# Casting the high parts of the attention weights on GpSimd in place of ScalarE, in a four-layer graph network

**Profile.** The page is one execution under the profiler, slowest core; times in us unless marked ns, Lnnn a source line. Parts: engine busy times, 40 slices in busy tenths (PEclk is TensorE's granted clock), DMA queues, the critical chain, the costliest instruction groups (busy, mean ns, idle before and its releaser), DMA issues.

```text
span 1631.3 us, 34788 instructions
## 1 busy us (share of the span) xinstructions
PE 1507.4 (92%) x11932; PEld 1259.6 (77%) x11932; DVE 1263.0 (77%) x3973; ACT 1189.2 (73%) x2765; POOL 727.8 (45%) x1607
## 2 busy tenths in 40 slices
PE   4699999999999999999999999999999999999987
PEld 3578787878878788787878878788887878878765
DVE  5588787878878788787878878787787878878763
ACT  2469596785959868596885959778595985959673
POOL 0046263453624446263453625446362544625452
PEclk9789999999999999999999999999999999999999
DMA  5000001010010100101010010100101010010000
GB/s 161 1 14 27 14 2 41 13 40 14 2 53 2 40 15 3 51 2 52 2 40 14 2 52 2 40 14 21 33 2 53 1 40 14 1 53 2 14 2 26
DMA packets 30205, 39.71 MB, mean 24 GB/s; under 512 B 2000, under 2 KB 21456, under 8 KB 30032
## 3 DMA queue, kind: packets, MB, share of 16 engines
q1 hardware_dynamic: 30032, 37.49, 7.3%
HBM read 29.10 MB, written 8.39 MB: 23 GB/s over the span
## 4 chain that ended last, share of the span: by engine, by line
PE 83%; ACT 8%; DVE 5%; issue 2%; DMA 1%; SPq 0%; POOL 0%; POOLq 0%; ACTq 0%; DVEq 0%
PE bank L381 26%; PE bank L506 13%; PE bank L517 7%; PE bank L401 7%; PE bank L499 6%; PE bank L413 6%; PE bank L420 6%; PE bank L419 6%; PE bank L528 3%; PE bank L440 3%; ACT alpha L625 2%; PE bank L460 2%; ACT scores L659 1%; DVE alpha L813 1%; DVE scores L895 1%
## 5 line engine op out<-in xcount | busy, mean ns | idle before, releaser
L729 POOL TENSOR_SCALAR scores<-scores,inverse 128x512 f32<-128x512 f32 x512 | 368.6, 726 | 150.6 <-DVE inverse L900 150.5
L895 DVE CUSTOM_DVE_ANT_0 scores<-bank,adj 128x512 f32<-128x512 f32 x512 | 339.0, 684 | 59.6 <-PE bank L499 36.4
L659 ACT ACTIVATE scores<-scores,minus_peak 128x512 f32<-128x512 f32 x512 | 376.2, 752 | 3.7 <-POOL minus_peak L724 1.7
L671 ACT COPY probs_t<-bank 128x512 f32<-128x512 f32 x512 | 285.8, 614 | 33.1 <-PE bank L506 33.1
L506 PE MATMUL bank<-ident,scores 128*128 128x128 f32 x2048 | 286.5, 275 | 6.7 <-POOL scores L729 3.5
L710 POOL TENSOR_SCALAR var_eps<-mean_var 128x1 f32<-128x1 f32 x256 | 62.2, 243 | 504.9 <-DVE mean_var L772 501.1
L506 PEld LDWEIGHTS bank<-ident,scores 128*128 128x128 f32 x2048 | 230.9, 140 | 56.9 <-issue 22.5
L575 ACT ACTIVATE ht<-bank 128x512 fp32r<-128x512 f32 x128 | 69.2, 592 | 190.8 <-PE bank L440 190.8
L724 POOL TENSOR_SCALAR minus_peak<-peak 128x1 f32<-128x1 f32 x512 | 113.3, 225 | 205.0 <-DVE peak L895 202.3
L381 PE MATMUL bank<-wg,ht 128*128 128x258 f32 (+1 forms) x768 | 163.0, 356 | 12.1 <-DVE dmax L949 11.6
L714 POOL TENSOR_TENSOR rstd<-var_eps,minus_half 128x1 f32<-128x1 f32 x256 | 152.6, 596 | 21.3
(11 more groups left out here) (126 smaller groups left out, 3205.8 us busy)
## 6 DMA issues: line engine op xcount, KB each, us to landing
adj<-in_adj_dram SPq DMA_DIRECT2D x16, 1024.0 KB, 6.1
x_raw<-in_x_dram SPq DMA_DIRECT2D x16, 512.0 KB, 3.8
out_dram<-x SPq DMA_DIRECT2D x16, 512.0 KB, 3.3
probs_t<-in_L_gnn_Wk_dram SPq DMA_DIRECT2D x4, 256.0 KB, 7.3
probs_t<-in_L_gnn_Wv_dram SPq DMA_DIRECT2D x2, 256.0 KB, 6.7
probs_t<-in_L_gnn_W_dram SPq DMA_DIRECT2D x1, 512.0 KB, 6.9
probs_t<-in_L_gnn_bk_dram SPq DMA_DIRECT2D x3, 128.0 KB, 7.9
probs_t<-in_L_gnn_aw_dram SPq DMA_DIRECT2D x1, 256.0 KB, 6.8
```

What stands on the lines that cost most here:

```text
L659: act.activation(scores[:, s, :], scores[:, s, :], ACT.Exp, bias=minus_peak[:, s:s + 1], accum_out=sums[:, s:s + 1]).then_inc(done["exp"], 1)
L671: act.copy(probs_t[:, unit % 2, head, :, half * P:(half + 1) * P], bank[b][:, :].rearrange("p (c n) -> p c n", n=P)).then_inc(done["p_copy ...
L729: pool.tensor_scalar(scores[:, s, :], scores[:, s, :], inverse[:, s:s + 1], 0.0, ALU.mult, ALU.add)\
L895: dve.tensor_tensor_reduce(scores[:, s, :], bank[b][:, :], adj[par][:, r, :], MASK_SCALE, LOWEST, ALU.mult, ALU.max, peak[:, s:s + 1]).the ...
```

**Timings so far.**

- median of 3 runs: 1632.78 us (1632.65 to 1634.37)
- the profiled execution: 1633.13 us, span 1631.3 us, mean granted TensorE clock 0.967
- busy, share of the span: TensorE 1507.4 us (92%), VectorE 1263.0 (77%), ScalarE 1189.2 (73%), GpSimd 727.8 (45%)
- the chain that ended last: TensorE 83%, ScalarE 8%, VectorE 5%, issue 2%

**Reference program.**

```python
h = jnp.maximum(_layernorm(x), 0.0)
# layer 0
Xw = X @ Wv + bv
e = leaky_relu(sj[:, None, :] + si[:, :, None] + ab[0], 0.2)
alpha_matrix = A * jnp.exp(e)
transition = alpha_matrix / (alpha_matrix.sum(-1, keepdims=True) + 1e-12)
for k in range(3):
    H = H + Xk @ Wk[k] + bk[k]
    Xk = jnp.einsum('bij,bjd->bid', transition, Xk)
x = x + relu(H)
# layer 1
A = s[..., :, None] + s[..., None, :]
A = jnp.tanh(A / 8.0) * 8.0
A = jnp.exp(jnp.where(A >= 0, A, 0.1 * A)) * A_shape
A = A / A.sum(-1, keepdims=True) * A_shape.sum(-1, keepdims=True)
x = x + A @ h @ w
# layer 2: attention, 8 heads of 32, scores times 2*adj, softmax, output projection
# layer 3: relu(concat(h, adj @ h / deg) @ W.T)
```

**Change tried.** The four casts per graph of layer 0 and the four of layer 1 are carried out by GpSimd, with its tensor copy, in place of ScalarE. They keep their places in `ORDER`, so GpSimd meets each one between the `negate`, `scale` and `x_bias` parts that it already had.

```diff
@@ -599,10 +599,6 @@
                     act.wait_ge(done["g_bias"], at("g_bias", i, g))
                     act.activation(alpha[:, i, :], row, ACT.Prelu, alpha=0.2, bias=sj[:, i:i + 1])\
                         .then_inc(done["e_pre"], 1)
-                elif name in ("a_high0", "a_high1"):
-                    product = "alpha" + name[-1]
-                    act.wait_ge(done[product], at(product, i, g))
-                    act.copy(alpha_high[:, i, :], alpha[:, i, :]).then_inc(done[name], 1)
                 elif name == "u_high":
                     act.wait_ge(done["mix1"], at("mix1", i, g))
                     act.copy(u_high[:, i, :], u[:, i, :]).then_inc(done["u_high"], 1)
@@ -713,6 +709,10 @@
                     pool.wait_ge(s_eps, eps)
                     pool.tensor_tensor(rstd[layer][:, i:i + 1], var_eps[:, layer, i:i + 1], minus_half[:, :], ALU.pow)\
                         .then_inc(done[name], 1)
+                elif name in ("a_high0", "a_high1"):
+                    product = "alpha" + name[-1]
+                    pool.wait_ge(done[product], at(product, i, g))
+                    pool.tensor_copy(alpha_high[:, i, :], alpha[:, i, :]).then_inc(done[name], 1)
                 elif name == "x_bias":
                     if g == 0 and i == 0:
                         pool.wait_ge(done["bias_sum"], 1)
```

**Outcome.** Change in run time: +4.6%.

The changed kernel takes 1708.94 us (median of 4 runs, 1708.2 to 1710.02) against 1633.08 us before (median of 4 runs; 1633.04, of 19 runs, in the experiments): 75.9 us more, a ratio of 1.0464 (95% interval 1.0446 to 1.0482). It is slower, as forecast, but by nearly three times the 27 us forecast, and outside the range.

What follows compares the result with a forecast made beforehand. TensorE, busy 92% of the span, was taken to bound the kernel. Transpose 9 delayed 1.9 us, counted as 1.7 us per graph, 16 times, gave 27 us more: 1660 us, range 1640 to 1676.

Steps and rivals of the forecast that it cites:

- TensorE bounds the kernel, and ScalarE's freed 5 us per graph shorten no wait: Whole kernel: TensorE busy 92% of the span; the 5 us of about 98 taken from ScalarE shorten no nameable wait.
- Nothing is won or lost in layer 1: Layer 1: GpSimd is idle and TensorE has 8.3 us of other matmuls ahead of the aggregation, so no change.
- The order on GpSimd holds back the transpose of tile 9: Layer 0: negates 13 to 15, x_bias 1, the fourth cast and scale 9 must follow the third cast, delaying transpose 9.
- That makes the transpose 1.9 us later: Layer 0: GpSimd's instructions after alpha, summed, start transpose 9 at 614.35 in place of 612.42, 1.9 us later.
- Almost none of it comes back: After transpose 9 TensorE is busy without a gap through the hops, so 1.7 us per graph is taken as lost.

**Why the forecast had the direction and the wait, but under half of the size.**

**The main cause, measured.** In layer 0 the third cast of a graph must wait for VectorE's product alpha. Put on GpSimd in the old order, it stands ahead of three negates, a bias addition and a softmax scale of the attention that used to run earlier, and TensorE's next transpose (that of the attention's tile 9) needs that scale. That transpose began 3.4 us later per graph, in the 15 graphs whose layer 0 is woven with the attention of the graph before: TensorE's waits there grew by 51.0 us. Behind the wait TensorE ran at a low clock, and the weight products took 24.3 us more. That is 75.3 us, where 75.9 us were lost by the medians and 76.9 us by the two profiled executions. With the same eight casts per graph on GpSimd, but the third and fourth behind the scale, the kernel took 1635.17 us, 2 us from the kernel before.

**"TensorE bounds the kernel, and ScalarE's freed 5 us per graph shorten no wait": right.** With layer 1's casts alone on GpSimd the kernel took 1632.37 us against 1633.04, no difference that can be measured (ratio 0.9988 to 1.0008). ScalarE lost 61 us of work in the changed kernel, and its exponentials ran earlier, but no wait of TensorE outside the one stretch shrank by more than a few us (the most is the wait for ScalarE's `ht`, from 25.8 to 23.1 us in all).

**"Nothing is won or lost in layer 1": right.** The run with layer 1's casts alone shows it: they took 1.0 us each at the median, and TensorE had 8 us of other matmuls ahead of the first product that needs them.

**"The order on GpSimd holds back the transpose of tile 9": right, and the cause of the wait.** The prediction named the instructions between the third cast and the scale in their order, and the trace of the changed kernel shows that chain link by link.

**"That makes the transpose 1.9 us later": mis-sized, 3.4 us measured.** The sum took GpSimd's instructions at the lengths that they have mostly (the cast at an estimate). In the chain that ended last of the changed kernel (start us, us, what) they are longer:

```profile
636.29 0.61 POOL alpha_high L715
636.90 0.74 POOL minus_peak L724 x2
637.65 0.69 POOL x L720
638.33 0.60 POOL minus_peak L724
638.93 1.02 POOL alpha_high L715
639.95 1.21 POOL scores L729
641.17 0.14 issue
641.30 0.63 PE bank L506 x4
641.93 3.55 PE bank L517 x32
```

The sum had 0.7 for the third cast, 1.3 for the negates and the addition, 0.7 for the fourth cast and 0.7 for the scale, 3.4 us in all. Measured were 0.61, 2.03, 1.02 and 1.21 us, 4.87 in all: 1.5 us more, which is the gap between 1.9 and 3.4. Each link that grew had a VectorE operation with two tensors in SBUF beside it: the multiplication into alpha beside the two negates, the subtractions into the low part beside the last negate, the cast and the scale. VectorE's subtraction grew as well, from a median of 0.68 to 1.06 us. With three of the four low parts of layer 0 computed from one tensor in place of two, in a shorter VectorE operation, the scale took 0.69 us again and the cast 0.87, the wait fell from 3.62 to 2.62 us, and the kernel took 1674.59 us. The warning was in the kernel before: its scale had a median of 0.695 us but a maximum of 1.21, and a negate of one column, 0.19 us as a rule, took 0.57 us beside VectorE's multiplication. The Trainium skill, "SBUF — State Buffer", section "Who interferes with whom", states that a VectorE instruction with two SBUF inputs contends with a GpSimd instruction that reads SBUF, and that the order of issue decides which of the two blocks. The casts agree: the third began 0.19 us ahead of VectorE's multiplication and took 0.61 us, and the multiplication 0.97 us where its median is 0.69; the fourth began while a subtraction was under way and took 1.08 us. The scale doesn't agree to the letter: by the trace it began 0.05 us ahead of the subtraction, and still took 1.21 us and the subtraction 0.69. The same section lists tensor_scalar among the operations that can contend with one tensor, too; VectorE's multiplication by a column, 0.47 us at its shortest and 0.91 at the median, agrees.

**The step that was missing: the clock.** The prediction priced the wait as idle time only and put what it does to TensorE's clock at nothing. In the changed kernel TensorE stood idle for 3.6 us, and in the 4.2 us behind it the granted clock averaged 0.59, so part of them ran at 1.2 GHz and not at 2.4; the 32 matmuls of the weight product took 3.62 us in place of 1.93. All 15 graphs show it (3.05 to 3.55 us in the chain, against 1.86 to 1.97 elsewhere). With 24 needless transposes put into each wait the transpose of tile 9 came as late as in the changed kernel, the clock stayed at 1.00, the product took 1.93 us, and the kernel took 1684.23 us: 24.7 us came back for nothing but keeping TensorE at work. The Trainium skill, "TensorE: Matmul & The Clock Gate", section "Part 1: The HAM clock gate", states that the array runs at 1.2 GHz after idling and at 2.4 GHz when busy; the granted clock in these rows agrees. This fall could have been expected from the kernel before: in layer 1 TensorE waits for VectorE and then for ScalarE, about 4 of 8 us, and the stretch behind shows a granted clock of 0.70.

```profile
651.00:659.00 8.00, 4.04 (x22) 3.02 (x21) 5.05 (x14) 6.24 (x13) 1.57 (x4) 0.87 0.63 198
659.00:667.00 8.00, 8.00 (x29) 6.45 (x28) 5.24 (x10) 6.39 (x13) 0.00 (x0) 0.70 0.01 2
```

**"Almost none of it comes back": right.** TensorE had no slack behind the stretch; the wait's growth and the slower products add up to the loss within 2 us. The prediction still took off 0.2 us per graph and used 16 graphs where 15 have the wait; each is small beside the other two.

**What to carry to other kernels.**

Moving work to an engine with idle time moves it into that engine's order: ask which instructions will stand behind the moved one that used to run before its input was ready, and put the moved one behind them; here the place of two casts was worth 74 us. Price a new wait of TensorE twice, as idle time and as the slower matmuls that may stand behind it. Take the lengths of GpSimd's instructions from where VectorE reads two tensors from SBUF beside them, not from the median: for the scale the maximum in the row (1.2 us against 0.7) was the right figure here.

**What the runs showed of the hardware that was not expected.**

A GpSimd instruction on a single column, 0.19 us as a rule, took 0.57 us beside a VectorE multiplication of 128x512, and 0.63 us beside a subtraction: the delay belongs to the neighbour and not to the size of the instruction. And waits of 3.2 to 3.6 us were followed by a lower clock in 15 of 15 graphs, waits of 2.3 to 2.6 us (with the low parts from one operand) in 6 of 15, the shortest of them among the six. With 2.84 us of transposes in the wait it happened in none: the weight products were busy 123.8 us in all, as in the kernel before.
